# Layer 1's maxima steps: two heads of 404 keys in place of one head of 808

### Which function is being tuned?

```python
# layer 1, cross-attention; x: 16 x 256 x 128, encoder_output: 16 x 1601 x 128, 16 heads
q, k, v = heads(xq @ wq.T), heads(enc @ wk.T), heads(enc @ wv.T)
scores = einsum('bhqd,bhkd->bhqk', q, k) / sqrt(8)
scores = where(mask == 0, -65504.0, scores)
out = einsum('bhqk,bhkd->bhqd', softmax(scores), v) @ wo.T
```

### Which lines change?

In layer 1 a maxima step now takes two heads and one range of 404 keys, as layer 0's does: its two matmuls use two row groups. VectorE adds the mask and takes the maximum in two operations of 404 columns, one for each head, both with the same columns of the mask. Layer 1's ranges of keys begin at 0, 399, 798 and 1197, as in layer 0, and four partial maxima per head, not two, go into the last reduction (NR). The number of steps and of matmuls stays as it was.

```diff
-CHUNKS = ((0, 399, 798, 1197), (0, 404, 793, 1197))
+CHUNKS = (0, 399, 798, 1197)
...
     def maxima(self, l, p, g):
-        if l == 0:
-            places = [(qt, j, c, CHUNKS[0][c]) for qt in range(QT) for c in range(4) for j in (2, 0)]
-        else:
-            places = [(qt, j + odd, c, CHUNKS[1][2 * c])
-                      for qt in range(QT) for odd in range(2) for c in range(2) for j in (2, 0)]
         out = []
-        for qt, j, c, k0 in places:
+        for qt, c, j in ((qt, c, j) for qt in range(QT) for c in range(4) for j in (2, 0)):
+            k0 = CHUNKS[c]
             step = self.put("mc", "MC", l=l, p=p, g=g, i=qt, j=j, c=c, k0=k0)
...
-        return [self.put("nr", "NR", "mc", l=l, p=p, g=g, c=4 if l == 0 else 2),
+        return [self.put("nr", "NR", "mc", l=l, p=p, g=g),
...
# TensorE
                     for h in range(2):
-                        j, k0 = (y.j + h, y.k0) if y.l == 0 else (y.j, y.k0 + h * CHUNK)
-                        rows = head_rows(j, ROWS)
+                        rows = head_rows(y.j + h, ROWS)
                         last = pe.matmul(d[:, h * BANK:h * BANK + CHUNK],
                                          T["qc"][y.p][rows, y.g, y.i * P:(y.i + 1) * P],
-                                         T["kc"][rows, y.g, k0:k0 + CHUNK], start=True, stop=True)
+                                         T["kc"][rows, y.g, y.k0:y.k0 + CHUNK], start=True, stop=True)
...
# VectorE
-                both = tile[:].rearrange("p (h n) -> p h n", h=2)[:, :, 0:CHUNK]
-                mask = T["mcross_q"][x.p][:, x.i, x.k0:x.k0 + 2 * CHUNK].rearrange("p (h n) -> p h n", h=2)
-                done = dve.tensor_tensor_reduce(both, both, mask, 1.0, -3e38, ALU.add, ALU.max,
-                                                T["chunk_max"][:, x.g % 2, x.i, x.j, x.c:x.c + 1])
+                mask = T["mcross_q"][x.p][:, x.i, x.k0:x.k0 + CHUNK]
+                for h in range(2):
+                    some = tile[:, h * BANK:h * BANK + CHUNK]
+                    done = dve.tensor_tensor_reduce(some, some, mask, 1.0, -3e38, ALU.add, ALU.max,
+                                                    T["chunk_max"][:, x.g % 2, x.i, x.j + h, x.c:x.c + 1])
             done.then_inc(M["d_read"], 1)
...
-                              T["chunk_max"][:, x.g % 2, :, :, 0:x.c], AX, ALU.max, negate=True).then_inc(M["maxima_made"], 1)
+                              T["chunk_max"][:, x.g % 2], AX, ALU.max, negate=True).then_inc(M["maxima_made"], 1)
```

### What did one profiled run look like?

The page is one execution under the profiler, slowest core; times in us unless marked ns, Lnnn a source line. Parts: engine busy times, 40 slices in busy tenths (PEclk is TensorE's granted clock), DMA queues, the critical chain, the costliest instruction groups (busy, mean ns, idle before and its releaser), DMA issues.

```text
span 5489.3 us, 101033 instructions
## 1 busy us (share of the span) xinstructions
PE 4937.0 (90%) x40898; PEld 2789.8 (51%) x41312; DVE 3496.5 (64%) x6335; ACT 2792.3 (51%) x5505; POOL 641.3 (12%) x660
## 2 busy tenths in 40 slices
PE   5888888888888888889899999999999999999999
PEld 2455555555555555555355544554455544554456
DVE  4666666665666666665566667666666666666664
ACT  1565565666655555665454444444444444444444
POOL 1111111111111111111110001101010101101000
PEclk7799999999999999998899999999999999999999
DMA  2112222222221222222122222222222222222211
GB/s 59 34 45 54 47 43 47 58 54 57 47 55 44 43 47 58 53 67 66 49 73 73 68 62 73 72 64 75 62 72 72 72 64 67 73 70 68 68 47 64
DMA packets 167976, 326.96 MB, mean 60 GB/s; under 512 B 25656, under 2 KB 76624, under 8 KB 167520
## 3 DMA queue, kind: packets, MB, share of 16 engines
q1 hardware_dynamic: 167520, 320.49, 23.6%
HBM read 237.40 MB, written 4.19 MB: 44 GB/s over the span
## 4 chain that ended last, share of the span: by engine, by line
PE 43%; DVE 4%; ACT 2%; issue 1%; POOL 1%; DVEq 0%
PE a L662 7%; PE sums L700 7%; PE a L670 6%; PE d L776 6%; PE a L764 5%; PE d L684 3%; DVE d L815 2%; ACT probs_c L971 1%; PE d L738 1%; PE d L585 1%; PE a L612 1%; PE d L732 1%; PE a L645 1%; PE d L605 1%; PE d L618 1%
## 5 line engine op out<-in xcount | busy, mean ns | idle before, releaser
L971 ACT ACTIVATE probs_c<-a 128x512 f32<-128x512 f32 (+1 forms) x3584 | 1833.9, 563 | 2084.6 <-PE a L670 2082.7
L815 DVE CUSTOM_DVE_ANT_0 d<-d,mcross_q 128x808 f32<-128x808 f32 x1024 | 1023.3, 1012 | 470.9 <-PE d L684 468.0
L808 DVE TENSOR_REDUCE chunk_max<-d 128x2 f32<-128x808 f32 x1024 | 1003.5, 998 | 288.7 <-PE d L684 280.1
L700 PE MATMUL sums<-probs_c,vc 128*32 128x256 f32 x13312 | 1113.6, 408 | 13.0 <-PEq L1238 12.8
L684 PE MATMUL d<-kc,qc 24*128 24x404 f32 x4096 | 1080.3, 433 | 34.0 <-DVE chunk_max L808 11.1
L670 PE MATMUL a<-qc,kc 25*128 25x256 f32 (+1 forms) x6656 | 934.4, 340 | 130.0 <-ACT probs_c L971 98.9
L670 PEld LDWEIGHTS a<-qc,kc 25*128 25x128 f32 (+1 forms) x6656 | 548.1, 187 | 820.4 <-issue 387.4
L776 PE MATMUL d<-w_back,hidden 128*128 128x128 f32 x4352 | 567.3, 285 | 25.8 <-DVE chunk_max L815 25.8
L776 PEld LDWEIGHTS d<-w_back,hidden 128*128 128x128 f32 x4352 | 542.7, 200 | 73.9 <-DVE chunk_max L815 34.7
L764 PE MATMUL a<-xT_e,w_in 128*128 128x256 f32 x2176 | 579.3, 413 | 0.0
L952 DVE SCALAR_TENSOR_TENSOR xe<-d,comb,xe 128x128 f32<-128x128 f32 x544 | 165.8, 347 | 589.6 <-PE d L776 589.6
(11 more groups left out here) (157 smaller groups left out, 4358.0 us busy)
## 6 DMA issues: line engine op xcount, KB each, us to landing
w_in<-in_experts SPq DMA_DIRECT2D x272, 256.0 KB, 3.1
w_back<-in_experts SPq DMA_DIRECT2D x272, 256.0 KB, 2.9
kc<-k_hi SPq DMA_DIRECT2D x1024, 50.0 KB
ctxT<-in_ctxT SPq DMA_DIRECT2D x32, 800.5 KB, 5.0
kc<-k_lo SPq DMA_DIRECT2D x512, 50.0 KB
mask_words<-in_mcross SPq DMA_DIRECT2D x32, 800.5 KB
mask_words<-in_mcrossT SPq DMA_DIRECT2D x32, 768.0 KB
out_x<-xe SPq DMA_DIRECT2D x32, 128.0 KB, 1.8
```

What stands on the lines that cost most here:

```text
L700: last = pe.matmul(acc[HP * j:HP * j + HP, :], T["vc"][x.p][0:x.kn, v0:v0 + HP], probs_of(T, x)[0:x.kn, j, half:half + S], start=x.j == 0, ...
L808: done = dve.tensor_reduce(T["chunk_max"][:, x.g % 2, x.i, x.j:x.j + 2, x.c], tile[:].rearrange("p (h n) -> p h n", h=2)[:, :, 0:CHUNK], A ...
L815: done = dve.tensor_tensor_reduce(both, both, mask, 1.0, -3e38, ALU.add, ALU.max, T["chunk_max"][:, x.g % 2, x.i, x.j, x.c:x.c + 1])
L971: act.activation(probs_of(T, x)[0:x.kn, x.j, 0:n], tile[0:x.kn, 0:n], ACT.Exp, scale=SCALE).then_inc(M["a_read"], 1)
```

### How long did it take before?

| what | value |
|---|---|
| time, median of 3 | 5493.64 us (5491.49 to 5499.58) |
| profiled execution | 5490.66 us, span 5489.3 us |
| TensorE matmuls busy | 4937.0 us (90%) |
| VectorE busy | 3496.5 us (64%) |
| ScalarE busy | 2792.3 us (51%) |
| layer 0's reduction of a maxima step | x1024, mean 998 ns |
| layer 1's masked reduction of a maxima step | x1024, mean 1012 ns |

### What was predicted before the run?

TensorE was taken to set the pace, busy 941 of 1000 us in a stretch of layer 1. The sum was 5493.6 - 144 + 64 + 10 = 5424 us, 8 times in 10 between 5360 and 5500 us.

### Faster or slower?

The kernel now needs 1.0% less time.

| | before | after |
|---|---|---|
| time, median of 4 | 5492.57 us | 5441.9 us (5421.1 to 5450.19) |
| ratio, 95% interval | | 0.9896 (0.9867 to 0.9926) |
| profiled execution's span | 5489.3 us | 5419.8 us |
| granted clock over the span | 0.936 | 0.933 (0.927 to 0.929 in the other three) |
| first masked reduction of layer 1 | 2576.3 us | 2573.5 us |

The kernel is 51 us faster. In the profiled executions all but 3 us of the gain lies in layer 1: its first masked reduction starts at 2573.5 us where it started at 2576.3. The profiled execution is the fastest of the four, so the traces differ by 70 us in span, more than the medians do.

A forecast was written before the change was run, and what follows sets the result against it.

The forecast's parts named there:

- The saving on TensorE: Layer 1's maxima steps: two row groups let matmuls overlap, 0.141 us less a step, 144 us off TensorE over 1024 steps.
- The longer VectorE step: Layer 1's masked operation: two of 404 columns instead of one of 808 lengthen a step by 0.17 to 0.31 us, say 0.24.
- The waits: TensorE waiting for VectorE to free `d`: 268 places times 0.24 give back 64 us, plus 10 us for new waits.
- The clock: Layer 1's granted clock falling half way to 0.92: some 84 us, ending near 5508 us; chance of slower 0.20.

### Why was the prediction right, and which of its terms were not?

The prediction was 5424 us, 70 us faster; measured were 5441.9 us, 51 us faster (ratio 0.9896, 0.9867 to 0.9926). Direction and range held. The cause is the one it named: in layer 1 the two matmuls of a maxima step now lie in two row groups and overlap. With TensorE's part alone (two row groups, but VectorE's one operation of 808 columns as before) the kernel took 5415.0 us, 77 us faster; with VectorE's part alone (two operations of 404 columns, but one row group as before) it took 5587.3 us, 96 us slower. The gain is TensorE's; VectorE's part only takes from it, 25 us when it is put on top of TensorE's part.

- *The saving on TensorE, forecast 144 us.* It was 129 us. The forecast subtracted layer 0's union of maxima matmuls (the time in which at least one of them runs) from layer 1's, 0.141 us a step. That union fell by more, from 0.592 to 0.428 us; layer 0 ran at a lower granted clock (0.92 against 0.98), so its row was no exact stand-in. But part of it lies under the score matmuls of the same beat: the union of scores and maxima, all matmuls that read the keys, fell only from 0.613 to 0.487 us a step. That matmuls in different row groups run side by side is also what the Trainium skill says (TensorEngine Tiling (Array Packing), Key Properties: "Tiles operate independently"); the trace agrees, with the fall of a maxima step's matmuls just given.
- *The longer VectorE step, forecast 0.24 us.* It was 0.11 us, 1.07 to 1.18 in the steps looked at: the second operation starts together with the accumulator read of the first, 0.51 us after the first began, although each is recorded as 0.59 to 0.62 us long. The recorded durations of two such operations must not be summed.
- *The waits, forecast 64 + 10 us.* The prediction let the longer step show in 268 places where TensorE already waited for VectorE's masked operation (the one that adds the mask and takes the maximum). Those were 108 matmuls and 160 weight loads; 108 x 0.11 would have given 12 us. After the change the matmuls waited 112 us for it, not 65: 46 us more. About half of that has nothing to do with the longer step: with TensorE's part alone the waits already rose to 86 us, probably since TensorE comes sooner to a buffer that is freed no sooner. That 64 + 10 lay near 46 is luck.
- *The clock, left out of the sum.* This is the step that failed. The prediction named a falling granted clock only as the way to a slower kernel, with 84 us for half the way to layer 0's 0.92, and put it at nothing in the sum. It fell less, but it did fall: over the span from about 0.936 to about 0.929, and in the stretch from 3500 to 4500 us of layer 1 from 0.98 to 0.96. By an estimate (the span times the granted clock is what a run would take at the full clock; the rest of a difference is put down to the clock) this gave back 34 us. What went before a fall shows in the trace after the change: at the start of one round VectorE was busy 9.4 of 10 us and TensorE, with short waits, 7.4; after that the clock was between 0.50 and 0.65 for 20 us, where before the change it was 0.64 to 0.67 for 10. The Trainium skill (TensorE: Matmul & The Clock Gate, "A second HAM failure mode: psum-queue depth-cycling") tells of a kernel whose short idle stretches between groups of matmuls, as it cycles through PSUM buffers, make the clock go up and down; that fits the waits ahead of this fall, none longer than 1.3 us. That the time VectorE takes moves the clock is shown by two runs: with VectorE's part alone, TensorE's work unchanged, the clock was 0.920 to 0.925, and by the same estimate 76 of the 96 us lost went that way; with the whole change but half the columns on VectorE it was 0.934 to 0.941, where the whole change has 0.925 to 0.930. But the reason that the prediction gave for a fall, the longer VectorE step, is not what made it fall here: with TensorE's part alone, VectorE's operation being as long as before, the clock was already 0.928 to 0.932, and 35 us went that way.

The sum as measured is -129 + 46 + 34 = -49 us, against -51. The forecast came out near in part by luck: waits taken 28 us too high (74 for 46) made up for more than half of a clock that was left out (34) and a saving taken 15 us too high (144 for 129).

VectorE was not slack, although its 674 busy us in 1000 made it look so. Halving the columns of its masked operations, with all else as in the change, won another 133 us (5439.9 to 5306.8). The Trainium skill (TensorEngine Tiling (Array Packing), PSUM Bottleneck) says that packing the array speeds TensorE but not the emptying of PSUM; these 133 us bear it out.

What stays open: why TensorE's part lowers the clock. With it alone the dips lie at the start of a round as with the whole change: VectorE was busy 9.5 of 10 us there and TensorE 8.3, and the next two slices of 5 us had a clock of 0.61 and 0.50. A full VectorE is not enough for a fall: with half the columns it was busy 9.4 of 10 us, TensorE 9.2, and the clock stayed at its full level. Nor do the waits for the masked operation alone order the kernels: VectorE's part alone has 90 us of them and the lowest clock, the whole change 112 us and a higher one. Nor is it shown why the split costs 96 us by itself and 25 us on top of TensorE's part.

### What carries over to other kernels?

When two matmuls with few rows stand behind each other, put them in different row groups, and count the saving from the union of everything that TensorE runs in that beat, not from the one line's busy time. Then look at who frees the buffer: here, of 129 us taken off TensorE, 46 came back as waits for VectorE and some 34 as a lower granted clock. Look for both where the other engine is fullest, in slices of a few microseconds, not in its mean share. And count waits by matmuls, not by matmuls and weight loads together.

### What did the runs show of the hardware that was not expected?

- Two masked reductions of 404 columns took 1.18 us of VectorE with both accumulator reads, one of 808 took 1.07: cutting one operation in two cost only 0.11 us. In the trace the second operation and the first's accumulator read start at the same time, 0.51 us after the first operation, which is recorded as 0.59 us long.
- A VectorE change that left TensorE's instructions alone cost 96 us, of which waits explain 25; the granted clock over the whole span fell from about 0.936 to about 0.923. Together with TensorE's part the same split cost only 25 us, and the clock hardly changed (0.928 to 0.932 without it, 0.925 to 0.930 with it).
- The granted clock fell to half with no long pause of TensorE before it: in the two slices of 5 us ahead of one of the longest falls after the change it was busy 3.37 and 3.99 us, and none of its waits there was longer than 1.3 us.
